# The distance of rank codes to a key's number: an absolute difference on ScalarE in place of an exclusive-or on VectorE

## The chip, the cores and the metric

The kernel runs on one core of one Trainium2 chip. The metric is the time of the whole program on the device in microseconds (us), as the median of several runs; less is better. Of the core's engines, TensorE (PE in the rows) multiplies matrices, VectorE (DVE) and ScalarE (ACT) do elementwise work, GpSimd (POOL) here only issues gathers, and SyncE (SP) issues the other transfers. Each engine runs its own list of instructions in order, and they wait for each other on semaphores.

## What is computed

A small language-model tower over 128 sequences of 128 tokens, 64 features wide: an n-gram embedding, softmax attention, a routed feed-forward block, a second attention block with an MLP, and at the end a product-key attention with 8 heads. The change lies in the last part. In each head every token takes the 16 best of 64 first keys and of 64 second keys, and of the 256 sums of such pairs the 16 best; their softmax weights a sum over rows of a table with 64 x 64 rows. The heart of it in the reference:

```python
sim = jnp.einsum('pbnhd,pkhd->pbnhk', q, pk_keys)
scores, idx = jax.lax.top_k(sim, PK_TOPK)
score = (scores[0][..., :, None] + scores[1][..., None, :]).reshape(b, n, HEADS, PK_TOPK * PK_TOPK)
final_scores, pk_idx = jax.lax.top_k(score, FINAL_TOPK)
final_scores = jax.nn.softmax(final_scores, axis=-1)
k = jnp.einsum('bnhk,bnhkd->bnhd', kv_scores, keys_table[ind])
v = jnp.einsum('bnhk,bnhkd->bnhd', kv_scores, values_table[ind])
```

## The kernel before

Two sequences (256 columns) are a group, and there are 64 groups. One iteration of the main loop has 64 steps and works on three groups at once: the front of the network for group i+2 (`front`), the selection for group i+1 (`select`, `codes`), and the last attention for group i (`back`, `scores`). Each engine's list is written out by hand in that order of steps; no scheduler moves anything. An iteration takes about 187 us, a quarter of it (16 steps) belongs to one dense head.

Of the 8 heads four are gathered: GpSimd fetches the 16 selected rows of the table with indirect transfers (`head_rows`, one transfer per rank), ScalarE scales them (`scalings`, line 706), TensorE sums them (`weighted_sum`, line 1389). The other four are dense: TensorE multiplies all 4096 table rows by a weight that is zero for pairs not selected. Per step it builds scores of two slots of pairs in `pair_ps` (`dense_pairs`, lines 1353 and 1355), ScalarE takes the exponential (`dense`, line 686), and TensorE multiplies by the table (`dense_sum`, line 1366). VectorE supplies masks (`bars_for`, line 897), which compare a rank with a count.

These ranks and counts come from `codes`, once per dense head. At stage 4 of the 16 steps VectorE writes for each token and each of 16 ranks a number `z` = 64 x (key's number) + (a code from 0 to 15; for the first keys minus a count, to which ScalarE adds 16 at line 668). SyncE stores it and loads it back into `distance[d % 2]`, spread so that each of 128 partitions (64 first keys, 64 second keys) sees all 16 x 256 numbers as int16 (`code_transfers`, line 454). Each partition then needs the code of the entry that holds its own key. At stage 11 VectorE takes the exclusive-or of all 4096 numbers with 64 x (the partition's key), line 1033: the entry of the own key becomes its code, from 0 to 16, every other entry is larger. At stage 12 VectorE takes the smallest of the 16 ranks by four halvings (line 1038, "the tree") and writes `code` (line 1044), which SyncE stores and loads back as `rankB` and `countB`; they are used from 12 steps later.

Around that place the lists run like this. ScalarE at stage 11: `b_probs` of the last attention (line 728), `dense` for slot k = 3, `scalings`; then stage 12 with `dense` k = 4, the exponential of the selection (line 652) and `scalings`. VectorE at stages 12 to 15: the tree, `bars_for`, for a gathered head two rounds of one-hot products over 800 columns that give `row_index` (lines 975 to 981), `b_neg` of the last attention (line 1052). TensorE at stage 16 waits for `b_probs` (line 1420), ScalarE for that waits for `b_neg`. In the third dense head's stage 12 ScalarE also has the gelu of the front, with two loads of function tables (lines 623 and 544).

Of the kernel before, what the change touches and what calls it, by code (L numbers as in the profile page):

```python
# [5 lines left out]
ACT = mybir.ActivationFunctionType  # L6
# [64 lines left out]
def constants():  # L71

    c = np.zeros((128, C_COLS), np.float32)
    c[:, C_ID:C_ID + 128] = np.eye(128)
    head = np.arange(DIM) // HEAD_DIM
    c[:DIM, C_BLOCK:C_BLOCK + DIM] = np.where(head[:, None] == head[None, :], 0.0, MASKED)
    c[:, C_IOTA:C_IOTA + PAIRS] = np.arange(PAIRS)
    for n, g in enumerate(GRAMS):
        c[g - 1:, C_GRAM + n] = 1.0 / (len(GRAMS) + 1)
    part = np.arange(128)  # L80
    c[:, C_PART] = part
    c[:, C_EPS] = EPS
    first = part < KEYS
    c[:, C_KEY] = KEYS * (part % KEYS)
    c[:TOP, C_ZBIAS] = TOP
    c[:, C_SIGN] = np.where(first, -1.0, 1.0)
    c[:, C_OFF] = np.where(first, TOP, 0)
    return c
# [23 lines left out]
def tower(nc, x, emb2, emb3, emb4, attn_w, wi_aug, route, wr, br, ws, bs, wo_ffn, bo, qkv_aug, norm_gb,  # L112
          fc1_aug, fc2, bfc2, wq_pk, pk_keys, wq_t, wo, tables_t, const, stage, out):
    ctx = ExitStack()
    with ctx:
# [34 lines left out]
        barred = sb("barred", [128, 128], BF16)  # L150
        causal = sb("causal", [128, 128], BF16)
        sel = sb("sel", [TILE_ROWS, 2, 128], BF16)
        key_bits = sb("key_bits", [128, 1], I16)
        index_all = sb("index_all", [TOK, SEQS + 2 * PAIR, INDEX_COLS], I32)


# [146 lines left out]
        rows_loaded = [sem(f"rows_loaded{r}") for r in range(RING)]  # L303
        scaled_ready, kv_done, kv_copied = sem("scaled_ready"), sem("kv_done"), sem("kv_copied")
        z_ready, zT_ps_ready, zT_ready = sem("z_ready"), sem("zT_ps_ready"), sem("zT_ready")
        z_stored, z_loaded = sem("z_stored"), sem("z_loaded")
        key_score_ready, scoreT_ps_ready, high_ready = sem("key_score_ready"), sem("scoreT_ps_ready"), sem("high_ready")
        resid_ready, mid_ready, pieces_ready = sem("resid_ready"), sem("mid_ready"), sem("pieces_ready")
        pieces_stored, tiles_loaded = sem("pieces_stored"), sem("tiles_loaded")
# [228 lines left out]
        def _(act):  # L538
# [120 lines left out]
            def codes(g, d, stage):  # L659
# [17 lines left out]
                elif stage == 9:  # L677
                    act.wait_ge(resid_ready, n + 1)
                    hold(act, g)
                    copy(pieces[:, 1, :], resid[:, :]).then_inc(mid_ready, 1)  # L680

            def dense(g, d, k):

                act.wait_ge(pair_ps_ready, tile_count(g, d, k))
                hold(act, g)
                nc.scalar.activation(pair_weight[:, k % 2, :], pair_ps[k % 2][:, :], ACT.Exp).then_inc(pair_weight_ready, 1)  # L686
# [65 lines left out]
            def body(i):  # L752
                for t in range(STEPS):
# [19 lines left out]
                        sum_copy(g, q)  # L773
                    if j == 4 and valid(i + 1):
                        select(i + 1, u)
                    g, q, r = scale_at(i, t)
                    if valid(g):
                        scalings(g, q, r)
# [13 lines left out]
        def _(dve):  # L792
# [226 lines left out]
            def codes(g, d, stage):  # L1019
# [6 lines left out]
                elif stage == 9:  # L1026
                    dve.wait_ge(mid_ready, n + 1)
                    hold(dve, g)
                    v.tensor_tensor(pieces[:, 2, :], resid[:, :], pieces[:, 1, :], ALU.subtract).then_inc(pieces_ready, 1)
                elif stage == 11:  # L1030
                    dve.wait_ge(z_loaded, 32 * (n + 1))
                    hold(dve, g)
                    v.tensor_scalar(distance[d % 2], distance[d % 2], key_bits[:, :], None, ALU.bitwise_xor)  # L1033
                elif stage == 12:
                    dve.drain()
                    width = TOP // 2
                    while width:
                        v.tensor_tensor(distance[d % 2][:, 0:width, :], distance[d % 2][:, 0:width, :], distance[d % 2][:, width:2 * width, :], ALU.min)  # L1038
                        dve.drain()
                        width //= 2  # L1040
                    if some(n):
                        dve.wait_ge(code_stored, 16 * n)
                        hold(dve, g)
                    v.tensor_scalar(code[:, :], distance[d % 2][:, 0, :], C[:, C_SIGN:C_SIGN + 1], C[:, C_OFF:C_OFF + 1], ALU.mult, ALU.add).then_inc(code_ready, 1)
# [44 lines left out]
                v.memset(rank_code[:, :, 1, r:r + 1], float(r))  # L1089
            dve.wait_ge(const_loaded, 16)  # L1090
            dve.wait_ge(stage_loaded, 16)
            v.tensor_copy(key_bits[:, :], C[:, C_KEY:C_KEY + 1])
            v.tensor_copy(ident_bf[:, :], ident)
            v.tensor_scalar(barred[:, :], ident, MASKED, None, ALU.mult)
            v.tensor_copy(causal[:, :], stage_sb[:, S_CAUSAL:S_CAUSAL + 128])
# [423 lines left out]
```

## Time and profile before

| | |
|---|---|
| median of 3 runs (lowest, highest) | 12241.06 us (12235.96, 12251.04) |
| the profiled execution, its span | 12260.88 us, 12259.0 us |
| busy: PE, DVE, ACT, POOL | 80%, 76%, 60%, 74% of the span |
| granted TensorE clock, mean | 0.906 of full speed |

The busy shares are averages over a loop in which the limit changes several times per head, so none of them says what a change is worth. The views to read are the chain that ended last, the order of time around stage 11, and the waits. "issue" in them is time in which an engine waited for nothing that the profile shows. Start times are microseconds from the span's start.

### The profile page before, as it was taken

How to read it: one execution, taken by the hardware profiler on the slowest of the kernel's cores; microseconds unless marked ns; L12 is line 12 of the kernel's file. 1: busy time of each engine (PE TensorE's matmuls, PEld its weight loads, DVE VectorE, ACT ScalarE, POOL GpSimd, SP SyncE). 2: the span in 40 equal slices, each digit the busy share in tenths (PEclk: the TensorE clock that was granted, in tenths of full speed). 3: DMA queues.
4: the chain of work that ended last, by engine and by line, in shares of the span. 5: the costliest groups of instructions: out<-in, count | busy, mean ns of one | idle time of the engine just before them, and what ended most of it. 6: DMA issues, size and time to landing. Idle time of an engine off the chain costs nothing.

```text
span 12259.0 us, 263925 instructions
## 1 busy us (share of the span) xinstructions
PE 9865.3 (80%) x52099; PEld 7158.7 (58%) x52099; DVE 9259.5 (76%) x45115; ACT 7308.5 (60%) x23169; POOL 9081.4 (74%) x8651
## 2 busy tenths in 40 slices
PE   6878888888788888887888878887888888887887
PEld 5556555555565555555555556555555555555555
DVE  5777777777777777777777777777777777777776
ACT  4656566565565565665656656566666565665565
POOL 3777777777777777777777777777777777777776
PEclk8999899898998998999999989899999999999898
DMA  5444444444444444444444444444444444444443
GB/s 160 112 112 109 110 106 113 106 114 107 111 110 111 106 111 108 113 108 111 107 111 108 110 108 110 109 109 110 110 110 112 109 110 109 112 109 112 107 110 94
DMA packets 1333278, 1355.75 MB, mean 111 GB/s; under 512 B 277592, under 2 KB 1157180, under 8 KB 1296636
## 3 DMA queue, kind: packets, MB, share of 16 engines
q1 hardware_dynamic: 1053836, 777.94, 25.1%
q0 software_dynamic: 277744, 558.79, 18.7%
q8 instruction: 624, 10.22, 0.4%
q14 instruction: 1074, 8.80, 0.3%
HBM read 1249.56 MB, written 86.13 MB: 109 GB/s over the span
## 4 chain that ended last, share of the span: by engine, by line
DVE 35%; PE 34%; issue 14%; DVEq 8%; POOL 4%; ACT 3%; DMA 2%; ACTq 0%; SPq 0%; POOLq 0%
PE dense_ps L1366 12%; DVE tile_store L1038 5%; DVE onehot L975 4%; DVE onehot L978 4%; PE pair_ps L1353 4%; PE kv_ps L1389 4%; POOL rows L494 3%; PE pair_ps L1355 3%; DVE tile_store L1033 3%; DVE bars L897 2%; DVE pairs L941 2%; PE turn_ps L1411 2%; DVEq L974 2%; DMA tile_store<-z_dram 1%; DVE pos L924 1%
## 5 line engine op out<-in xcount | busy, mean ns | idle before, releaser
L494 POOL DMA_INDIRECT rows<-folded_dram,row_index x8192 | 8619.4, 1052 | 2905.7 <-issue 2767.7
L1366 PE MATMUL dense_ps<-pair_weight,table 128*128 128x256 f32 x16384 | 4665.8, 411 | 2.0 <-ACT pair_weight L686 2.0
L1366 PEld LDWEIGHTS dense_ps<-pair_weight,table 128*128 128x128 f32 x16384 | 3056.7, 208 | 398.0 <-issue 12.4
L686 ACT ACTIVATE pair_weight<-pair_ps 128x512 f32<-128x512 f32 x4096 | 2444.7, 597 | 1264.8 <-PE pair_ps L1355 1107.2
L706 ACT ACTIVATE rows<-rows,weight 128x128 f32<-128x128 f32 x8192 | 2812.9, 395 | 93.4 <-DMA rows<-folded_dram,row_index 82.9
L1353 PE MATMUL pair_ps<-bars,barred 128*128 128x512 bf16 x4096 | 1699.3, 415 | 332.6 <-DVE bars L897 292.6
L1355 PE MATMUL pair_ps<-tile_store,sel 96*128 96x256 bf16 x8192 | 1712.9, 293 | 0.0
L897 DVE TENSOR_TENSOR bars<-rankB,countB 128x1024 bf16<-128x1024 bf16 x2048 | 1404.4, 686 | 44.2 <-issue 10.1
L1355 PEld LDWEIGHTS pair_ps<-tile_store,sel 96*128 96x128 bf16 x8192 | 859.8, 105 | 672.2 <-issue 169.3
L1420 PE MATMUL turn_ps<-C,b_probs 128*128 128x128 f32 x1024 | 328.9, 321 | 1036.3 <-ACT b_probs L728 1016.6
L1389 PE MATMUL kv_ps<-C,rows 128*128 128x128 f32 x8192 | 1066.6, 273 | 0.0
L1389 PEld LDWEIGHTS kv_ps<-C,rows 128*128 128x128 f32 x8192 | 922.1, 141 | 52.2
L728 ACT ACTIVATE b_probs<-turn_ps,b_neg 128x128 f32<-128x128 f32 x1024 | 372.5, 364 | 923.4 <-DVE b_neg L1052 923.3
L1420 PEld LDWEIGHTS turn_ps<-C,b_probs 128*128 128x128 f32 x1024 | 155.3, 152 | 1285.3 <-issue 1222.9
L1353 PEld LDWEIGHTS pair_ps<-bars,barred 128*128 128x128 bf16 x4096 | 445.2, 109 | 569.0 <-issue 435.4
L1038 DVE TENSOR_TENSOR tile_store<-tile_store 128x2048 int16<-128x2048 int16 (+3 forms) x1024 | 674.7, 659 | 77.7 <-issue 0.4
L1052 DVE TENSOR_REDUCE b_neg<-turn_ps 128x1 f32<-128x128 f32 x1024 | 290.3, 283 | 525.9 <-ACT v_rows L540 523.7
L1424 PE MATMUL turn_ps<-v_rows,b_probsT 128*128 128x64 f32 x2048 | 388.5, 274 | 314.6 <-ACT b_probsT L540 309.2
L1424 PEld LDWEIGHTS turn_ps<-v_rows,b_probsT 128*128 128x128 f32 x2048 | 363.3, 205 | 431.7 <-issue 371.9
L1411 PE MATMUL turn_ps<-kvT,x4T_cur 64*128 64x128 f32 x2048 | 565.9, 361 | 0.0
L494 POOL DMA_INDIRECT emb<-in_emb,index_cur x390 | 400.2, 1026 | 207.5 <-issue 118.3
L975 DVE TENSOR_TENSOR onehot<-best_pos,C 128x800 f32<-128x800 uint32 x512 | 509.7, 995 | 44.0
(203 smaller groups left out, 14598.8 us busy)
## 6 DMA issues: line engine op xcount, KB each, us to landing
tile_store<-z_dram SPq DMA_DIRECT2D x512, 512.0 KB
tile_store<-piece_dram SPq DMA_DIRECT2D x2048, 96.0 KB
rows<-folded_dram,row_index POOLq DMA_INDIRECT x8192
rankB<-code_dram SPq DMA_DIRECT2D x2048, 64.0 KB
countB<-code_dram SPq DMA_DIRECT2D x2048, 32.0 KB
piece_dram<-pieces SPq DMA_DIRECT2D x256, 192.0 KB
rows<-in_tables_t SPq DMA_DIRECT2D x16, 1024.0 KB, 6.1
code_dram<-code SPq DMA_DIRECT2D x256, 64.0 KB
```

What stands on the lines that cost most here:

```text
L494: return nc.gpsimd.indirect_dma_start(out=dst, out_offset=None, in_=table, in_offset=bass.IndirectOffsetOnAxis(ap=index, axis=0))
L686: nc.scalar.activation(pair_weight[:, k % 2, :], pair_ps[k % 2][:, :], ACT.Exp).then_inc(pair_weight_ready, 1)
L706: last = nc.scalar.activation(rows[:, q % RING, k, :], rows[:, q % RING, k, :], ACT.Copy, scale=weight[:, h, s, k:k + 1])
L897: v.tensor_tensor(bars[:, k // 2 % 2, :, :], rankB[d % 2][:, jb:jb + 4, :], countB[d % 2][:, k // 4:k // 4 + 1, :].broadcast_to([128, 4, C ...
L975: v.tensor_tensor(onehot[:, :, :], best_pos[:, s, :].unsqueeze(2).broadcast_to(shape), iota.unsqueeze(1).broadcast_to(shape), ALU.is_equal)
L1038: v.tensor_tensor(distance[d % 2][:, 0:width, :], distance[d % 2][:, 0:width, :], distance[d % 2][:, width:2 * width, :], ALU.min)
L1353: mm(ps[:, :], barred[:, :], bars[:, k // 2 % 2, 2 * (k % 2):2 * (k % 2) + 2, :].rearrange("p a t -> p (a t)"), start=True, stop=False)
L1355: last = mm(ps[:, COLS * jh:COLS * (jh + 1)], sel[:, jh, :], tiles[d % 2][:, k, :], start=False, stop=(jh == 1))
L1366: last = mm(dense_ps[:, 0:COLS], table[:, d, 2 * k + jh, :], pair_weight[:, k % 2, COLS * jh:COLS * (jh + 1)], start=(k == 0 and jh == 0), ...
L1389: last = mm(sum_ps, rows[:, q % RING, k, :], ident, start=(k == 0), stop=(k == TOP - 1), is_transpose=True)
L1411: mm(score_ps[p], x4T_cur[:, TOK * s:TOK * (s + 1)], kvT[0:DIM, h, s, :], start=True, stop=False)
L1424: mm(y_ps[p], b_probsT[p][:, :], v_rows[p][:, :], start=True, stop=True).then_inc(y_ps_ready, 1)
```

## The change

The exclusive-or leaves VectorE. ScalarE has a new function `distances`, called at stage 11 behind `dense` and `sum_copy` and ahead of `scalings`: it waits for the loaded numbers, and writes in place the absolute value of (number - 64 x key), with the key's constant now negative and added as the bias. The entry of the own key still becomes its code (0 to 16), any other is at least 48. The tree's first instruction on VectorE waits for the new semaphore `distance_ready` in place of a drain. The 16-bit copy of the constant, `key_bits`, goes away.

```diff
-    c[:, C_KEY] = KEYS * (part % KEYS)
+    c[:, C_KEY] = -KEYS * (part % KEYS)
...
+            def distances(g, d):
+
+                n = DENSE * g + d
+                act.wait_ge(z_loaded, 32 * (n + 1))
+                hold(act, g)
+                nc.scalar.activation(distance[d % 2], distance[d % 2], ACT.Abs, bias=C[:, C_KEY:C_KEY + 1]).then_inc(distance_ready, 1)
...
+                    if t % 16 == 11 and valid(i + 1):
+                        distances(i + 1, t // 16)
                     g, q, r = scale_at(i, t)
...
-                elif stage == 11:
-                    dve.wait_ge(z_loaded, 32 * (n + 1))
-                    hold(dve, g)
-                    v.tensor_scalar(distance[d % 2], distance[d % 2], key_bits[:, :], None, ALU.bitwise_xor)
                 elif stage == 12:
-                    dve.drain()
+                    dve.wait_ge(distance_ready, n + 1)
+                    hold(dve, g)
                     width = TOP // 2
```

VectorE's list in the main loop at stages 11 and 12 of the third dense head, before (`y_sum` is of the last attention, `best_pos` of the selection, `tile_store` is the buffer of `distance`):

```order
L1067 SCALAR_TENSOR_TENSOR y_sum<-turn_ps,b_rsum,y_sum 128x64 [waits y_ps_ready]
L1031 REGISTER_ALU
L1033 TENSOR_SCALAR tile_store<-tile_store,key_bits 128x4096 [waits z_loaded]
L970 MAX_INDEX best_pos<-best,pairs_rest 128x8 x2
L1038 TENSOR_TENSOR tile_store<-tile_store 128x2048
L1038 TENSOR_TENSOR tile_store<-tile_store 128x1024
L1038 TENSOR_TENSOR tile_store<-tile_store 128x512
L1038 TENSOR_TENSOR tile_store<-tile_store 128x256
```

and with the change:

```order
L1072 SCALAR_TENSOR_TENSOR y_sum<-turn_ps,b_rsum,y_sum 128x64 [waits y_ps_ready]
L978 MAX_INDEX best_pos<-best,pairs_rest 128x8 x2
L1043 TENSOR_TENSOR tile_store<-tile_store 128x2048 [waits distance_ready]
L1043 TENSOR_TENSOR tile_store<-tile_store 128x1024
L1043 TENSOR_TENSOR tile_store<-tile_store 128x512
L1043 TENSOR_TENSOR tile_store<-tile_store 128x256
```

The exclusive-or and its wait for `z_loaded` are gone, and the tree has a wait for `distance_ready`.

ScalarE's list at the same place, before:

```order
L686 ACTIVATE pair_weight<-pair_ps 128x512 [waits pair_ps_ready]
L706 ACTIVATE rows<-rows,weight 128x128 x2
L684 REGISTER_ALU
L686 ACTIVATE pair_weight<-pair_ps 128x512 [waits pair_ps_ready]
L649 REGISTER_ALU
L652 ACTIVATE expbest,expsum<-best,negbest 128x16 [waits best_ready]
L652 ACTIVATE expbest,expsum<-best,negbest 128x16
L706 ACTIVATE rows<-rows,weight 128x128 [waits weight_ready,rows_loaded2]
```

and with the change:

```order
L692 ACTIVATE pair_weight<-pair_ps 128x512 [waits pair_ps_ready]
L684 REGISTER_ALU
L686 ACTIVATE tile_store<-tile_store,C 128x4096 [waits z_loaded]
L712 ACTIVATE rows<-rows,weight 128x128 x2
L690 REGISTER_ALU
L692 ACTIVATE pair_weight<-pair_ps 128x512 [waits pair_ps_ready]
L648 REGISTER_ALU
L651 ACTIVATE expbest,expsum<-best,negbest 128x16 [waits best_ready]
L651 ACTIVATE expbest,expsum<-best,negbest 128x16
L712 ACTIVATE rows<-rows,weight 128x128 [waits weight_ready,rows_loaded2]
```

One instruction over 128 x 4096 numbers now stands between `pair_weight` of k = 3 and the scalings of the same step, with the wait for `z_loaded`; everything behind it keeps its order. In the whole program ScalarE has as many loads of function tables as before.

## Rows read from the trace of the kernel before

**Rows 1.** The page: the chain that ended last, by engine, then by line.

```profile
DVE 35%; PE 34%; issue 14%; DVEq 8%; POOL 4%; ACT 3%; DMA 2%; ACTq 0%; SPq 0%; POOLq 0%
PE dense_ps L1366 12%; DVE tile_store L1038 5%; DVE onehot L975 4%; DVE onehot L978 4%; PE pair_ps L1353 4%; PE kv_ps L1389 4%; POOL rows L494 3%; PE pair_ps L1355 3%; DVE tile_store L1033 3%; DVE bars L897 2%; DVE pairs L941 2%; PE turn_ps
```

**Rows 2.** Groups by form: line, engine, operation, tiles, shapes, count | busy us, mean ns | idle before, releaser.

```profile
L1033 DVE TENSOR_SCALAR tile_store<-tile_store,key_bits 128x4096 int16<-128x4096 int16 x256 | 338.9, 1324 | 20.3 <-DMA tile_store<-z_dram 20.1
...
L706 ACT ACTIVATE rows<-rows,weight 128x128 f32<-128x128 f32 x8192 | 2812.9, 395 | 93.4 <-DMA rows<-folded_dram,row_index 82.9 <-issue 0.2
L686 ACT ACTIVATE pair_weight<-pair_ps 128x512 f32<-128x512 f32 x4096 | 2444.7, 597 | 1264.8 <-PE pair_ps L1355 1107.2 <-issue 122.7
...
L590 ACT ACTIVATE scratch<-front_b 128x256 f32<-128x256 f32 x64 | 24.6, 384 | 17.5 <-PE front_b L1235 15.1
```

**Rows 3.** Order of time, ScalarE, then VectorE: a result handed over (start us, duration us).

```profile
6130.34 0.40 ACT L540 ACTIVATE pieces<-resid 128x256 bf16<-128x256 f32 x1
...
6130.89 0.43 DVE L1029 TENSOR_TENSOR pieces<-resid,pieces 128x256 bf16<-128x256 f32 x1 [1.45 <-ACT pieces L540]
```

**Rows 4.** Order of time, ScalarE: the row behind the place of the change, four heads.

```profile
6042.63 0.69 ACT L706 ACTIVATE rows<-rows,weight 128x128 f32<-128x128 f32 x2
...
6088.00 0.69 ACT L706 ACTIVATE rows<-rows,weight 128x128 f32<-128x128 f32 x2
...
6135.56 0.68 ACT L706 ACTIVATE rows<-rows,weight 128x128 f32<-128x128 f32 x2
...
6186.80 0.70 ACT L706 ACTIVATE rows<-rows,weight 128x128 f32<-128x128 f32 x2
```

**Rows 5.** Order of time, VectorE: exclusive-or and tree of minima of the same four heads.

```profile
6043.53 1.50 DVE L1033 TENSOR_SCALAR tile_store<-tile_store,key_bits 128x4096 int16<-128x4096 int16 x1
...
6046.81 2.86 DVE L1038 TENSOR_TENSOR tile_store<-tile_store 128x2048 int16<-128x2048 int16 x4
...
6089.09 1.29 DVE L1033 TENSOR_SCALAR tile_store<-tile_store,key_bits 128x4096 int16<-128x4096 int16 x1
...
6090.99 2.86 DVE L1038 TENSOR_TENSOR tile_store<-tile_store 128x2048 int16<-128x2048 int16 x4
...
6135.61 1.49 DVE L1033 TENSOR_SCALAR tile_store<-tile_store,key_bits 128x4096 int16<-128x4096 int16 x1
...
6137.71 2.86 DVE L1038 TENSOR_TENSOR tile_store<-tile_store 128x2048 int16<-128x2048 int16 x4
...
6188.10 1.29 DVE L1033 TENSOR_SCALAR tile_store<-tile_store,key_bits 128x4096 int16<-128x4096 int16 x1
...
6189.99 2.86 DVE L1038 TENSOR_TENSOR tile_store<-tile_store 128x2048 int16<-128x2048 int16 x4
```

**Rows 6.** Waits: engine, tile and line <- what it waited for: us, times, longest.

```profile
PE turn_ps L1420 <- ACT b_probs L728: 1016.6, 375, 6.1
ACT b_probs L728 <- DVE b_neg L1052: 923.3, 260, 4.8
```

**Rows 7.** Order of time, ScalarE, then TensorE: the third head from its gelu on.

```profile
6092.18 1.28 ACT L623 ACT_TABLE_LOAD   x1 [1.65 <-PE front_b L1285]
...
6095.80 0.41 PE L1424 MATMUL turn_ps<-v_rows,b_probsT 128*128 128x64 f32 x2 [1.55 <-ACT b_probsT L540]
...
6102.47 0.30 PE L1420 MATMUL turn_ps<-C,b_probs 128*128 128x128 f32 x1 [1.68 <-ACT b_probs L728]
...
6103.14 1.03 PE L1366 MATMUL dense_ps<-pair_weight,table 128*128 128x256 f32 x4
...
6111.15 0.61 PE L1190 MATMUL front_a<-C,xn 128*64 128x128 f32 x2 [2.20 <-DVE xn L816]
...
6112.40 1.91 PE L1366 MATMUL dense_ps<-pair_weight,table 128*128 128x256 f32 x4
```

**Rows 8.** Order of time, GpSimd: a gather behind a wait, a gather under an exclusive-or.

```profile
6055.17 0.94 POOL L494 DMA_INDIRECT rows<-folded_dram,row_index  x1 [3.47 <-issue]
...
6089.23 1.96 POOL L494 DMA_INDIRECT rows<-folded_dram,row_index  x1 [0.30 <-issue]
```

More of the change, by code:

```diff
@@ L152, in tower @@
         sel = sb("sel", [TILE_ROWS, 2, 128], BF16)
-        key_bits = sb("key_bits", [128, 1], I16)
         index_all = sb("index_all", [TOK, SEQS + 2 * PAIR, INDEX_COLS], I32)
@@ L305, in tower @@
         z_ready, zT_ps_ready, zT_ready = sem("z_ready"), sem("zT_ps_ready"), sem("zT_ready")
-        z_stored, z_loaded = sem("z_stored"), sem("z_loaded")
+        z_stored, z_loaded, distance_ready = sem("z_stored"), sem("z_loaded"), sem("distance_ready")
         key_score_ready, scoreT_ps_ready, high_ready = sem("key_score_ready"), sem("scoreT_ps_ready"), sem("high_ready")
@@ L1029, in codes @@
                     v.tensor_tensor(pieces[:, 2, :], resid[:, :], pieces[:, 1, :], ALU.subtract).then_inc(pieces_ready, 1)
-                elif stage == 11:
-                    dve.wait_ge(z_loaded, 32 * (n + 1))
+                elif stage == 12:
+                    dve.wait_ge(distance_ready, n + 1)
                     hold(dve, g)
-                    v.tensor_scalar(distance[d % 2], distance[d % 2], key_bits[:, :], None, ALU.bitwise_xor)
-                elif stage == 12:
-                    dve.drain()
                     width = TOP // 2
@@ L1091, in _ @@
             dve.wait_ge(stage_loaded, 16)
-            v.tensor_copy(key_bits[:, :], C[:, C_KEY:C_KEY + 1])
             v.tensor_copy(ident_bf[:, :], ident)
```

## The prediction

> **What bounds the kernel now.** I read the chain that ended last first. It is shared by VectorE (35%) and TensorE (34%), with 3% for ScalarE, and the exclusive-or of line 1033 is itself in it with 3% [rows 1]; its 256 instances took 338.9 us, 2.8% of 12259, so practically every one of them is on the path [rows 1, 2]. In order of time each dense head (16 steps, about 47 us) is first a stretch in which TensorE sets the pace and then, from stage 9, one in which VectorE does: it takes over a result of ScalarE, runs the selection, the exclusive-or, the tree, masks and one-hot products without a pause, and releases TensorE again through `b_neg` and `b_probs`. That second hand-over is the wait of line 1420 for `b_probs`, 1016.6 us, and of `b_probs` for `b_neg`, 923.3 us, near 4 us per head if shared over 256 [rows 6]. So right behind stage 11 ScalarE and TensorE have some microseconds of slack and VectorE has none. What counts is when the tree can start.
>
> **Part 1: what is removed.** 256 exclusive-ors of 1.32 us on VectorE [rows 2]. If nothing took their place the tree would start earlier by 1.29 to 1.50 us in each head [rows 5], 339 us in all. That is the most the change can give on this path.
>
> **Part 2: what is added on ScalarE.** One pass over 4096 numbers per partition. No row has that size or 16-bit input on ScalarE. From PSUM, 512 columns took 597 ns and 256 took 384 ns, so 0.832 ns per column, and a scaling of 128 columns from SBUF with one per-partition operand took 395 ns [rows 2]. That gives 395 + 3968 x 0.832 = 3697 ns, 3.70 us. The bounds are wide: 1.29 us if ScalarE took 16-bit numbers at VectorE's speed for the same tile [rows 5], and some 4.0 us if the pass were a tenth slower per column than the rows. I take 3.70, since all three ScalarE rows fit one slope. 256 x 3.70 is 947 us of new ScalarE work for 339 us taken off VectorE.
>
> The Trainium skill (ScalarE: Activation LUTs, Rules for kernel authors) speaks against this move: simple arithmetic belongs on VectorE, which is up to about three times faster per element on 16-bit data. The traced row of VectorE agrees, at 1.29 us against the estimated 3.70.
>
> **Part 3: when the tree can start.** The new instruction stands where ScalarE now begins the scalings of the step, at 6042.63, 6088.00, 6135.56 and 6186.80 in four successive heads [rows 4]. Its result reaches VectorE 3.70 us later plus a hand-over of 0.15 us (a piece ends at 6130.74, VectorE starts on it at 6130.89) [rows 3], together 3.85 us. Against the tree's start in the same heads [rows 5]:
> - second head: 6046.48 against 6046.81, 0.33 us earlier (VectorE has a normalisation in between here, which hides more);
> - third: 6091.85 against 6090.99, 0.86 later;
> - fourth: 6139.41 against 6137.71, 1.70 later (ScalarE is late here, it has copied `sims`);
> - first of the next group: 6190.65 against 6189.99, 0.66 later.
>
> VectorE itself gets to the tree 1.3 us earlier and now waits there for 1 to 3 us; queued behind that wait are the tree, `code`, the masks, the one-hot products, `b_neg`, and behind those the gathers and TensorE. The sum is 2.89 us per group of 64, 185 us.
>
> **Part 4: the numbers may land late.** The wait for the loads moves to ScalarE's list, ahead of its scalings. VectorE waited 20.1 us for them in all [rows 2]. ScalarE comes to its place 0.05 to 1.3 us ahead of the exclusive-or's start [rows 4, 5], so it will wait more often than VectorE did, and what lands after the place moves the tree by the same amount. Between 0 and 0.3 us per head (77 us); I take 15 us, near the row.
>
> **Part 5: ScalarE's own delay.** Everything behind the place on ScalarE is 3.70 us late: the scalings, the exponentials of `dense`, `b_probsT`. I cost it at nothing, because of the cover named above: 4 us per head in which TensorE waits for VectorE's `b_neg` at line 1420 [rows 6]. The tightest is the third head. Its table load waits 1.65 us for TensorE, so ScalarE is some 2.1 us late behind the gelu; TensorE then waits about 3 us in place of 1.55 at line 1424 and uses up the 1.68 us at line 1420, which itself moves by 0.86 [rows 7]. It just fits. If the cover were gone in that head alone, each further microsecond of lateness would cost 64 us.
>
> **Part 6: GpSimd.** A gather that takes 0.94 us took 1.96 under an exclusive-or [rows 8], so GpSimd gets 1.02 us back per head, 261 us in all. GpSimd holds 4% of the chain [rows 1], mostly at the program's ends; 4% of 261 is 10 us of gain. Elsewhere GpSimd waits: the 3.47 us ahead of one gather end where the one-hot products give the row numbers [rows 8].
>
> The Trainium skill (SBUF — State Buffer, Who interferes with whom) has a rule for it: a VectorE instruction that uses both its ports locks GpSimd out for its whole length, and ScalarE has ports of its own. The two gathers agree with the first half; by this rule alone the change would be a gain, and how large is the third rival's sum.
>
> **The sum.** 185 + 15 - 10 = 190 us. On the profiled execution, 12260.9 us, that is 12451; its time stands 0.16% above the median of the three runs, 12241, and 12241 + 190 = **12431 us**, 1.6% slower.
>
> **Rival 1: the pass is short (faster).** The tree starts on time, summed over four heads, if the pass takes 3.70 - 2.89/4 = 2.98 us; below that the change gains. If ScalarE took two 16-bit numbers per step, 3968 x 0.416 gives 2.05 us in all, 1.65 less per head. The second head would then stop at VectorE's own path, 1.50 earlier, the others would stand at -0.79, +0.05 and -0.99: 3.23 us earlier per group, 207 us, 12034 us. For it: VectorE gains from 16 bits in the same tile [rows 5]. Against it: the three rows of ScalarE lie on one slope, but none has 16-bit input [rows 2]. I give it 0.07.
>
> **Rival 2: the delay goes through on ScalarE and TensorE (much slower).** If the exponentials behind the place, and not the tree, came to set the end in the third and fourth head, these would lose the whole 3.70 us in place of 0.86 and 1.70: 2.84 + 2.00 = 4.84 us per group, 310 us more, 12741 us. For it: the third head's table loads and the thin 1.68 us [rows 7]. Against it: 4 us of cover on average [rows 6]. I give it 0.13.
>
> **Rival 3: GpSimd set the pace all along (faster).** Then its 261 us are gained, 11980 us. For it: a gather takes 0.94 us and the next follows after 0.30, and an iteration has 135 of them [rows 8]. Against it: its share of 4% in the chain, and its waits for VectorE [rows 1, 8]. I give it 0.04.
>
> **Rival 4: TensorE's clock moves (little or no loss).** In the third head a wait of 2.20 us for `xn` is followed by table products that took 1.91 us in place of 1.03, at the lower of the two clock levels, in the stretch where TensorE sets the pace [rows 7]. With two such groups and the pair products beside them that costs about 2.5 us. If ScalarE's delay spreads TensorE's waits, so that the lower clock falls in VectorE's stretch instead, those 2.5 us come back, 160 us: 12271 us. It can also go the other way and cost as much in a head that had no low clock. I give the gain 0.09.
>
> **How the numbers follow.** The forecast has 0.64 (its own range 12350 to 12530: pass of 3.6 to 4.0 us, 0 to 77 us for the landings). That the change does nothing measurable, the ends of these cases meeting near 12241, has 0.03. The range of 12265 to 12640 takes in the forecast, rival 4 and the nearer half of rival 2's chance (the delay goes through in part); left out are rivals 1 and 3, the case of no change, and the rest of rival 2, together 0.2. A measurement of this kernel can tell some 0.2% from no change, 24 us. Faster by more: 0.11 from rivals 1 and 3 and 0.02 from an overshoot of rival 4, 0.13. Within 0.2%: 0.03 and a part of rival 4, 0.05. Slower by more: 0.82.
>
> **What would show it.** Right: the pass on ScalarE at 3.6 to 3.8 us, 256 times; VectorE waiting for it in front of the tree for the shift plus the exclusive-or's time, 1.17 + 2.15 + 3.19 + 1.95 = 8.46 us per group, 541 us in all, and most in the fourth head; the wait at line 1420 about as long as before except in the third head, where it nearly closes; gathers of 1.96 us gone. Wrong: a pass below 3 us (rival 1), TensorE waiting for `pair_weight` in the stretch where it sets the pace (rival 2), a span below before with GpSimd's waits as they were (rival 3), or a granted clock clearly above 0.906 (rival 4).

## The result and the profile after

The changed kernel takes 12438.81 us (median; 12416.95 to 12445.6), against 12241.06: a ratio of 1.0157 [1.0142, 1.0173], 198 us slower where 190 were forecast. The profiled execution has a span of 12437.0 us, 178 more than the profiled one before.

The page of the changed kernel: busy times, then the chain that ended last by engine and by line, then groups (line, engine, operation, tiles, count | busy, mean ns | idle before, releaser):

```profile
PE 9894.4 (80%) x52099; PEld 7147.9 (57%) x52099; DVE 8954.0 (72%) x44858; ACT 8162.5 (66%) x23425; POOL 8725.8 (70%) x8651
...
PE 36%; DVE 25%; issue 12%; ACT 12%; DVEq 5%; DMA 4%; POOL 4%; ACTq 1%; SPq 0%; POOLq 0%
PE dense_ps L1370 13%; ACT tile_store L686 7%; DVE tile_store L1043 5%; PE pair_ps L1357 4%; DVE onehot L986 4%; DVE onehot L983 4%; PE pair_ps L1359 4%; PE kv_ps L1393 3%; POOL rows L493 3%; DMA tile_store<-z_dram 3%; DVE bars L905 2%; PE turn_ps L1415 2%; DVEq L982 1%; DVE pos L932 1%; ACT rows L712 1%
...
L493 POOL DMA_INDIRECT rows<-folded_dram,row_index x8192 | 8271.0, 1010 | 3443.3 <-issue 2819.9
...
L686 ACT ACTIVATE tile_store<-tile_store,C 128x4096 int16<-128x4096 int16 x256 | 949.0, 3707 | 25.7 <-DMA tile_store<-z_dram 24.0
```

Against [rows 1], VectorE fell from 35% to 25% of the chain and ScalarE rose from 3% to 12%. The exclusive-or's 3% has gone and the new pass holds 7%. Of its 256 instances practically all are in the chain again: 949.0 us is 7.6% of the span. So the pass took the exclusive-or's place on the path, at 3707 ns against 1324 [rows 2].

The four heads that answer to [rows 4, 5], in order of time, ScalarE's pass and the first row of the tree by turns (start us, duration us, wait and its releaser):

```profile
6125.64 3.71 ACT L686 ACTIVATE tile_store<-tile_store,C 128x4096 int16<-128x4096 int16 x1
...
6129.49 1.99 DVE L1043 TENSOR_TENSOR tile_store<-tile_store 128x2048 int16<-128x2048 int16 x2 [1.00 <-ACT tile_store L686]
...
6170.45 3.70 ACT L686 ACTIVATE tile_store<-tile_store,C 128x4096 int16<-128x4096 int16 x1
...
6174.30 1.99 DVE L1043 TENSOR_TENSOR tile_store<-tile_store 128x2048 int16<-128x2048 int16 x2 [1.96 <-ACT tile_store L686]
...
6216.48 3.70 ACT L686 ACTIVATE tile_store<-tile_store,C 128x4096 int16<-128x4096 int16 x1
...
6220.32 2.06 DVE L1043 TENSOR_TENSOR tile_store<-tile_store 128x2048 int16<-128x2048 int16 x2 [3.18 <-ACT tile_store L686]
...
6269.82 3.71 ACT L686 ACTIVATE tile_store<-tile_store,C 128x4096 int16<-128x4096 int16 x1 [0.16 <-DMA tile_store<-z_dram]
...
6273.68 1.99 DVE L1043 TENSOR_TENSOR tile_store<-tile_store 128x2048 int16<-128x2048 int16 x2 [1.98 <-ACT tile_store L686]
```

These are the second, third and fourth head and the first of the next group. The hand-over is 0.14 us (6125.64 + 3.71 to 6129.49), and the four waits are 1.00, 1.96, 3.18 and 1.98 us, where 1.17, 2.15, 3.19 and 1.95 were forecast.

The waits of the changed kernel (engine, tile and line <- what it waited for: us, times, longest):

```profile
PE turn_ps L1424 <- ACT b_probs L734: 935.7, 301, 6.0
ACT b_probs L734 <- DVE b_neg L1057: 877.1, 261, 4.8
POOL rows L493 <- DVE row_index L989: 623.4, 70, 73.0
DVE tile_store L1043 <- ACT tile_store L686: 529.3, 256, 4.7
...
PE dense_ps L1370 <- ACT pair_weight L692: 200.0, 251, 2.9
```

Line 1424 here is line 1420 of before: its wait shrank by 81 us and that of `b_probs` by 46 [rows 6], so most of the cover is still there. Two rows are new in size. GpSimd's wait for row numbers was 138.0 us before, so what the gathers lost in busy time (8619.4 to 8271.0 us) turned into waiting. And TensorE's wait for `pair_weight` was 2.0 us.

**Where in a head the time went.** From the start times in the order of time I took two stretches of each head: T, from VectorE's last piece (the `pieces` row of [rows 3]) to the tree's first row, and S, from the first `b_neg` behind the tree to the next head's `pieces` row, in which TensorE sets the pace. Between them lie 12.0 us in the first head (12.3 to 12.4 in e1_spare_pass, e2_no_distance, e4_not_fourth, e5_split, w1_before_fill and x2_none_fill) and 10.5 in the others (only in e7_stage10 11.2 in the third head). Means over the 60 groups in the middle of the program, in us. The last column is the whole length of a group against before (188.75 us), times 64; it agrees with the differences of the spans to within 25 us. The table comes from one profiled execution of each kernel; those of e2_no_distance and of before lie 200 us apart, their medians 151.

| kernel | T: first, second, third, fourth | S: first, second, third, fourth | sums of T, S | x 64 |
|---|---|---|---|---|
| before | 6.59, 8.99, 8.03, 7.00 | 26.20, 26.06, 27.16, 35.32 | 30.6, 114.7 | |
| changed | 7.29, 8.79, 8.73, 8.71 | 25.82, 26.21, 28.09, 34.85 | 33.5, 115.0 | +202 |
| e1_spare_pass | 6.72, 9.02, 8.07, 6.75 | 26.19, 25.82, 29.18, 34.93 | 30.6, 116.1 | +109 |
| e2_no_distance | 5.38, 8.02, 6.85, 5.64 | 25.53, 25.84, 29.42, 35.16 | 25.9, 116.0 | -202 |
| e5_split | 6.19, 8.26, 7.55, 6.73 | 26.33, 26.35, 28.99, 35.14 | 28.7, 116.8 | +34 |
| w1_before_fill | 6.60, 8.87, 8.19, 6.62 | 25.34, 24.04, 27.07, 33.66 | 30.3, 110.1 | -290 |
| w2_after_fill | 7.89, 8.75, 8.60, 9.07 | 25.34, 23.87, 26.85, 32.94 | 34.3, 109.0 | -130 |
| x1_spare_fill | 6.76, 8.93, 8.05, 6.76 | 25.08, 24.24, 28.06, 33.17 | 30.5, 110.6 | -273 |
| x2_none_fill | 5.39, 8.21, 6.51, 5.64 | 25.25, 23.95, 27.04, 34.22 | 25.8, 110.5 | -562 |
| x3_split_fill | 6.74, 8.22, 7.66, 6.66 | 24.81, 23.90, 26.93, 33.38 | 29.3, 109.0 | -451 |

The second line is the result in short: T grew by 0.70, -0.20, 0.70 and 1.71, which is 2.91 us, where the forecast had 2.89. S moved by -0.38, 0.15, 0.93 and -0.47, only 0.23 us in all, but its parts are not small. The third head's 0.93 is where the experiments lead.

### The profile page after: what moved, and what is told of

The parts are those of the page before. It is cut to its first block, busy times and chain, and to the rows that moved or that the text cites. A ratio compares the mean times of both kernels' runs of the same rounds, so it can differ in the third digit from the quotient of the medians.

```text
span 12437.0 us, 263912 instructions
## 1 busy us (share of the span) xinstructions
PE 9894.4 (80%) x52099; PEld 7147.9 (57%) x52099; DVE 8954.0 (72%) x44858; ACT 8162.5 (66%) x23425; POOL 8725.8 (70%) x8651
## 4 chain that ended last, share of the span: by engine, by line
PE 36%; DVE 25%; issue 12%; ACT 12%; DVEq 5%; DMA 4%; POOL 4%; ACTq 1%; SPq 0%; POOLq 0%
PE dense_ps L1370 13%; ACT tile_store L686 7%; DVE tile_store L1043 5%; PE pair_ps L1357 4%; DVE onehot L986 4%; DVE onehot L983 4%; PE pair_ps L1359 4%; PE kv_ps L1393 3%; POOL rows L493 3%; DMA tile_store<-z_dram 3%; DVE bars L905 2%; PE turn_ps L1415 2%; DVEq L982 1%; DVE pos L932 1%; ACT rows L712 1%
## 5 line engine op out<-in xcount | busy, mean ns | idle before, releaser
L493 POOL DMA_INDIRECT rows<-folded_dram,row_index x8192 | 8271.0, 1010 | 3443.3 <-issue 2819.9
L686 ACT ACTIVATE tile_store<-tile_store,C 128x4096 int16<-128x4096 int16 x256 | 949.0, 3707 | 25.7 <-DMA tile_store<-z_dram 24.0
```

Source lines behind the costliest of these rows:

```text
L493: return nc.gpsimd.indirect_dma_start(out=dst, out_offset=None, in_=table, in_offset=bass.IndirectOffsetOnAxis(ap=index, axis=0))
L686: nc.scalar.activation(distance[d % 2], distance[d % 2], ACT.Abs, bias=C[:, C_KEY:C_KEY + 1]).then_inc(distance_ready, 1)
```

## The experiments

The kernel before took 12235.36 us (median) beside the e1 to e4 kernels, 12241.66 beside w1, w2, e5 and e7, and 12245.61 beside x1 to x3.

### ScalarE's delay alone, and VectorE's relief alone

e1_spare_pass keeps the exclusive-or on VectorE and puts the new pass on ScalarE at the same place, over a spare buffer:

```diff
+            def spare_pass(g, d):
+
+                act.wait_ge(z_loaded, 32 * (DENSE * g + d + 1))
+                hold(act, g)
+                nc.scalar.activation(spare[:, :, :], spare[:, :, :], ACT.Abs, bias=C[:, C_KEY:C_KEY + 1])
```

> The exclusive-or stays on VectorE. ScalarE makes in addition a pass of the same size (128 x 4096 int16, absolute value with a bias) over a spare buffer at stage 11, with the wait for the loaded numbers, and nobody waits for its result. Main theory (only the start of the tree counts, ScalarE's own delay lies under the wait for b_neg): 12241 to 12275 us. Rival (the delay of ScalarE goes through to TensorE): most of the change's loss comes without any later tree, 12350 us or more. TensorE waits for pair_weight by some 200 us in all under both, since it did with the change.

Measured: 12365.64 us, ratio 1.0108 [1.0091, 1.0125]. A pass for which nobody waits costs 130 us, which lies in the rival's range. That is not what my part 5 says.

e2_no_distance does the reverse:

```diff
-                    v.tensor_scalar(distance[d % 2], distance[d % 2], key_bits[:, :], None, ALU.bitwise_xor)
```

> The exclusive-or is left out and nothing takes its place, so the codes are meaningless; the wait for the loaded numbers stays on VectorE. Main theory (VectorE is on the path at stage 11 in every head): the tree starts 1.29 to 1.50 us earlier in 256 heads, 339 us less, 11900 to 11960 us. Rival (the exclusive-or was mostly hidden, the path was a parallel one): 12150 us or more. GpSimd's rival would give 261 us less, 11980 us; its idle time behind waits tells whether it set the pace.

Measured: 12084.6 us, ratio 0.9879 [0.9863, 0.9896]. All four trees start earlier (T falls by 1.2, 1.0, 1.2 and 1.4), but only 151 us come out: the time lies between the theory's span and the rival's, and both missed. In both kernels S of the third head is 2.0 to 2.3 us longer than before, and the stretch between T and S in the first head 0.3 to 0.4; elsewhere S moved by 0.7 at most, downward. What is different there the windows show, in four kernels: busy time of each engine in the piece of a third head ahead of the product of `xn` (line 1190 of before), then in the piece behind it. The column behind POOL is TensorE's granted clock as a share of full speed, where 1.00 is 2.4 GHz and the lower level 1.2 GHz is 0.5.

Before, two third heads:

```profile
5913.62:5923.31 9.69, 6.80 (x29) 4.62 (x29) 8.63 (x60) 5.85 (x18) 7.25 (x9) 0.82 0.47 119
5923.31:5940.33 17.02, 16.14 (x93) 12.38 (x94) 11.05 (x70) 12.04 (x40) 13.06 (x14) 1.00 0.33 82
6101.46:6111.15 9.69, 5.33 (x29) 3.74 (x30) 8.63 (x60) 5.82 (x18) 7.25 (x9) 0.93 0.50 125
6111.15:6130.89 19.74, 18.86 (x93) 14.06 (x94) 11.07 (x71) 12.18 (x40) 15.16 (x16) 0.86 0.31 77
```

e1_spare_pass, two third heads:

```profile
5959.72:5969.41 9.69, 6.28 (x34) 4.37 (x33) 8.63 (x60) 5.80 (x18) 7.25 (x9) 0.94 0.62 128
5969.41:5989.58 20.17, 19.09 (x94) 14.37 (x97) 11.08 (x70) 12.53 (x40) 15.41 (x16) 0.86 0.30 74
6342.45:6352.13 9.68, 6.20 (x32) 4.20 (x32) 8.62 (x60) 5.80 (x18) 7.24 (x9) 1.00 0.47 121
6352.13:6369.48 17.35, 16.27 (x94) 12.69 (x97) 11.06 (x70) 12.41 (x40) 13.56 (x13) 1.00 0.29 70
```

e2_no_distance, one:

```profile
5812.92:5822.80 9.88, 5.69 (x29) 3.75 (x30) 8.71 (x60) 5.82 (x18) 7.44 (x9) 0.98 0.51 125
5822.80:5841.26 18.46, 17.41 (x91) 13.28 (x94) 11.06 (x70) 12.16 (x40) 14.19 (x15) 0.92 0.34 81
```

The changed kernel, two:

```profile
6184.78:6194.46 9.68, 5.38 (x30) 3.74 (x30) 8.62 (x59) 5.82 (x18) 7.24 (x9) 1.00 0.46 115
6194.46:6211.81 17.35, 16.31 (x93) 12.37 (x94) 11.14 (x71) 12.29 (x40) 13.39 (x14) 1.00 0.33 81
5799.76:5809.44 9.68, 5.38 (x30) 3.74 (x29) 8.62 (x59) 5.82 (x18) 7.24 (x9) 1.00 0.48 124
5809.44:5828.13 18.69, 17.81 (x93) 13.49 (x94) 11.14 (x70) 12.28 (x40) 14.42 (x15) 0.91 0.27 68
```

The first piece ends when VectorE has `xn`, and it lasts 9.7 us whether the clock in it is 0.82 or 1.00: a low clock there costs nothing. In the second piece TensorE sets the pace, for nearly the same products (91 to 94): 17.0 to 17.4 us at 1.00, 18.5 to 18.7 at 0.91 to 0.92, 19.7 to 20.2 at 0.86. The kernel before mostly had its low clock in the first piece. There it fell behind a wait for `b_probs`, 1.85 us long in the first of these heads. In the edited kernels TensorE's waits ahead of that place are of other lengths, and the low clock that reaches into the second piece begins in the wait for `xn` ahead of it (in all these heads of e1_spare_pass and e2_no_distance) or up to 1.4 us behind that wait (in most of the changed kernel's).

The same reading over the 60 third heads of each kernel (second piece: mean length of those with the full clock throughout, of the others, of all; then the mean time at the lower level in it), in us:

| kernel | full clock | some low clock | all | at the lower level |
|---|---|---|---|---|
| before | 17.06 (48 heads) | 19.15 (12) | 17.47 | 0.86 |
| e1_spare_pass | 17.40 (13) | 20.06 (47) | 19.48 | 4.27 |
| e2_no_distance | none | 19.54 (60) | 19.54 | 5.06 |
| changed | 17.22 (19) | 18.96 (41) | 18.41 | 2.68 |

So within one kernel, too, a third head with a low clock in its second piece is about 2 us longer. Each microsecond at the lower level lengthens the piece by about half a microsecond, from head to head in all four kernels. As an estimate, the clock in this one piece takes 64 x 3.41 x 0.49, some 107 of e1_spare_pass's 130 us, and 64 x 4.20 x 0.5, some 134 us, out of what e2_no_distance could have gained. That TensorE's waits bring the low clock is not shown by this; the fillers below test it.

### Half a pass, and three heads of four

e3_half_pass is the changed kernel with ScalarE's pass over ranks 0 to 7 only:

```diff
-nc.scalar.activation(distance[d % 2], distance[d % 2], ACT.Abs, ...
+nc.scalar.activation(distance[d % 2][:, 0:TOP // 2, :], distance[d % 2][:, 0:TOP // 2, :], ACT.Abs, ...
```

> The changed kernel with the pass over ranks 0 to 7 only (128 x 2048, estimated 1.99 us in place of 3.71); the other ranks keep their raw numbers, so the codes are meaningless. Main theory: the tree starts 1.72 us earlier in three heads and 1.17 earlier in the second, where VectorE's own path ends last: 6.3 us per group less, 12030 us (12000 to 12070), faster than the kernel before. Rival (the loss comes from ScalarE's load as such): half of the loss stays, about 12340 us.

Measured: 12086.79 us, ratio 0.9871 [0.9855, 0.9888]. A line of its trace (duration ns: shortest, median, longest):

```profile
L686 ACT ACTIVATE tile_store<-tile_store,C x256: 1992/2001/2055, 168.6 to 11975.9; 128x2048 int16<-128x2048 int16 x128
```

On a straight line between 12086.79 us at 2.00 us per pass and 12438.81 at 3.71, the pass would cost nothing (12235 us) at 2.72 us, near the 2.98 of my first rival. The slope of that line is 206 us of time per us of pass; four trees in 64 groups would give 256 if each waited for the pass at both ends. So the time does hang on the length of the pass, and the rival fell on that length alone. The 12086.79 us are 17 above the span of the expectation.

e4_not_fourth gives the fourth head, which lost most, its exclusive-or back, and ScalarE makes no pass there:

```diff
+ACT_RANKS = (16, 16, 16, 0)
...
+                elif stage == 11 and ACT_RANKS[d] < TOP:
+                    dve.wait_ge(z_loaded, 32 * (n + 1))
+                    hold(dve, g)
+                    first = TOP - ACT_RANKS[d]
+                    v.tensor_scalar(distance[d % 2][:, 0:first, :], distance[d % 2][:, 0:first, :], key_bits[:, :], None, ALU.bitwise_xor)
```

> The changed kernel, but in the fourth dense head of each group VectorE keeps the exclusive-or and ScalarE makes no pass. Main theory: the fourth head cost 1.70 us in the order of time and carries most late landings, so 109 to 130 us come back, 12300 to 12335 us. Rival (each head costs the same quarter of the loss of 198 us): 12390 us.

Measured: 12405.57 us, ratio 1.0137 [1.012, 1.0154], only 33 us below the changed kernel. The theory's 12300 to 12335 missed, and the rival's 12390 is nearer. The fourth tree did start earlier, as expected (T 7.01 against 8.71, its head's period 1.5 us shorter), but the first and third head grew by 0.4 and 0.7 us (the second shrank by 0.3), the first mostly between T and S, the third again in S (28.82 against 28.09). In the third head's second piece the lower level has 3.52 us against 2.68, which at half a microsecond each is 0.4 us, about half of its growth. Why the rest and the first head's part came is not shown.

### TensorE's waits filled

To take the clock out of play I gave TensorE something to do in its long waits: products with weights of zero into the open accumulation of `dense_ps`, which add nothing.

```diff
+FILL = {16: 11, 32: 6, 48: 2, 0: 8, 2: 4, 150: 3}
...
+            def fill(t):
+
+                for _ in range(FILL.get(t, 0)):
+                    mm(dense_ps[:, 0:COLS], nil[:, :], table[:, 0, 0:2, :].rearrange("p a d -> p (a d)"), start=False, stop=False)
```

The numbers are steps and counts; 150 stands for a place ahead of the product of `xn`. w1_before_fill is the kernel before with it, w2_after_fill the changed kernel (with three at step 46 in place of two at 48).

> The kernel before, with idle matrix products on TensorE where it waits at the end of VectorE's stretch: zero weights added to the open sum in dense_ps (11, 6, 2 and 8 ahead of the transposes of b_probs in the four heads, 4 at step 2 and 3 ahead of the transposes of xn at step 50; 0.43 us each at full clock). The output is unchanged. Theory (the low clock behind these waits costs time in TensorE's stretches, 9.3, 4.9, 0.9 and 14.9 us of it per head before): the granted clock goes above 0.97 and the time falls by 5 to 11 us per group, to 11550 to 11900 us. Rival (the low clock is harmless): 12241 us or more, by what the products delay.

> The changed kernel with the same idle products (3 ahead of line 1428 at step 46 in place of 2 at step 48, where its waits are). Theory: with the clock out of play in both, the change costs what the later start of the tree costs, 2.91 us per group as read in the two profiles: this kernel stands 150 to 220 us above w1_before_fill. Rival (the loss of the change is the clock's): the two stand within 60 us.

Measured: 11990.28 us for w1_before_fill, ratio 0.9792 [0.9775, 0.9808], and 12141.28 for w2_after_fill, 0.992 [0.9902, 0.9937]. The cores line of w1_before_fill and groups of its page:

```profile
core 0: 11992.2 us, clock 0.968
```

```profile
L1369 PE MATMUL dense_ps<-pair_weight,table 128*128 128x256 f32 x16384 | 4284.3, 384 | 2.4 <-ACT pair_weight L688 2.4
...
L1432 PE MATMUL dense_ps<-table,nil 128*128 128x256 f32 x4278 | 1164.3, 425 | 294.8 <-issue 294.6
```

TensorE does 1164 us more and the kernel is 2.1% faster: the clock rose from 0.906 to 0.968 and the table products from 411 ns to 384. It is less than was forecast (11550 to 11900); the gathers, below, can be why. The windows of the third heads agree: with the fillers in, 299 of 300 second pieces (w1_before_fill, w2_after_fill and the three kernels below) have the full clock throughout, and their means are 17.1 to 17.4 us. So TensorE's waits do bring the low clock, and the low clock does cost time. With the clock nearly out of play the change costs 12141.28 - 11990.28 = 151 us. T grows by 1.29, -0.12, 0.41 and 2.45 us there, 4.0 in a group; S gives 1.1 back, and the stretch between them in the first head 0.4.

Then the same fillers in three kernels whose times the trees alone do not explain:

> The exclusive-or stays on VectorE, ScalarE makes an extra pass of 3.7 us over a spare buffer at stage 11, for which nobody waits, and TensorE's waits are filled with idle matmuls as in w1_before_fill (11990.28 us). Without the fillers the spare pass cost 130 us. The clock theory: those 130 us were TensorE's lower clock in the third dense head and not ScalarE's delay itself, so with the waits filled the pass costs 0 to 25 us: 11990 to 12015. The rival, that ScalarE's delay goes through by itself: 100 us or more: 12090 to 12125.

> The exclusive-or is left out and nothing put in its place (the kernel scores with the wrong distances), with the idle matmuls of w1_before_fill. Without them this saved 151 us, though the four trees started 1.2, 1.0, 1.2 and 1.4 us earlier, which is 4.7 us in a group and 302 in the program. The clock theory: the third head's TensorE stretch took the other half back, so with the waits filled the whole 302 us comes out: 11990 - 302 = 11690 (11650 to 11760). The rival, that something other than the clock ends the wait half of the time: 11830 to 11850, the same 151 us as without.

> The ranks are shared: ScalarE takes the absolute difference for 10, 12, 9 and 5 of the 16 ranks of the four heads, VectorE the exclusive-or for the others (the output is unchanged), with the idle matmuls of w1_before_fill. Without them the split gave 12270.59, though its trees started 1.9 us per group earlier than in the kernel before. The clock theory: 64 groups by 1.9 us come out, 11990 - 122 = 11870 (11830 to 11920), which beats every kernel so far. The rival, that the split's gain is lost to something else: 11990 or more.

| edit | without fillers | with fillers | against before | against w1_before_fill |
|---|---|---|---|---|
| spare pass on ScalarE | 12365.64 | 12016.86 | +130 | +27 |
| exclusive-or left out | 12084.6 | 11706.48 | -151 | -284 |
| ranks shared (e5, below) | 12270.59 | 11831.95 | +29 | -158 |
| the change | 12438.81 | 12141.28 | +198 | +151 |

The clock theory gave 0 to 25, -302 and -122 us for the first three, its rival 100 or more, -151 and 0. The numbers lie near the theory (27 is just above its span, 158 above its 122). But there is a rival here that these three runs do not exclude: GpSimd. The gathers of w1_before_fill, then of x2_none_fill:

```profile
L496 POOL DMA_INDIRECT rows<-folded_dram,row_index x8192 | 8641.1, 1055 | 2624.4 <-issue 2528.4
...
L496 POOL DMA_INDIRECT rows<-folded_dram,row_index x8192 | 8400.5, 1025 | 2595.2 <-issue 2502.0
```

GpSimd leaves 0.305 us between two gathers even when it waits for nothing (the median in every kernel), and 8192 of them are 2499 us: nearly all of the idle time in these rows. Its idle time above that, per group in the middle of the program, was 5.5 us before and 14.3 in the changed kernel. With the fillers it is 0.9 in w1_before_fill, 0.7 in x1_spare_fill, 0.4 in x2_none_fill and 0.1 in x3_split_fill, and only w2_after_fill keeps 8.9. In those four GpSimd hardly stops, and a group cannot be shorter than its gathers:

| kernel | GpSimd busy | rest of the span | busy against w1_before_fill | time against w1_before_fill |
|---|---|---|---|---|
| w1_before_fill | 9094.6 | 2897.6 | | |
| x1_spare_fill | 9112.7 | 2887.0 | +18 | +27 |
| x2_none_fill | 8851.0 | 2867.8 | -244 | -284 |
| x3_split_fill | 8978.0 | 2848.6 | -117 | -158 |

Most of each difference is GpSimd's own time. Its share of the chain is 4, 25, 6 and 51% in these four, so in w1_before_fill and x2_none_fill another path ends at about the same time. That has three consequences. w1_before_fill stopped at 11990 us where GpSimd was nearly full. The 284 us of x2_none_fill need the exclusive-or's hold on the gathers to be gone, and not only an earlier tree. And the 27 us of x1_spare_fill can be small because a later ScalarE hides under the gathers. What carries the share of the clock in e1_spare_pass is therefore the estimate of 107 us from its own windows, with which the 103 us that the fillers took off agree, and not the fillers alone. The 151 us between w2_after_fill and w1_before_fill would be more if GpSimd did not hold the latter back.

A second reading in x1_spare_fill, its waits:

```profile
PE dense_ps L1379 <- ACT pair_weight L695: 168.6, 197, 2.5
```

TensorE waits there for `pair_weight` nearly as long as in the changed kernel (200.0 us), and yet only 27 us are lost. I had named this wait as the sign of rival 2. In e1_spare_pass, where GpSimd does not set the pace, the same wait is 149.0 us, and of its 130 us the clock leaves some 23. So this wait is mostly not a loss.

### Sharing the ranks, and a stage earlier

The trees alone would let a shorter pass on ScalarE be free. e5_split shares the 16 ranks of each head. It is built like e4_not_fourth, with `ACT_RANKS = (10, 12, 9, 5)`: ScalarE takes so many ranks of the four heads, VectorE the exclusive-or for the others. e7_stage10 calls `distances` a step earlier:

```diff
-                    if t % 16 == 11 and valid(i + 1):
+                    if t % 16 == 10 and valid(i + 1):
```

> The distance is shared by rank: ScalarE makes the absolute difference for the last 10, 12, 9 and 5 of 16 ranks in the four heads, VectorE the exclusive-or for the others at the same time; the output is unchanged. By the rows of before the tree starts 0.63, 0.87, 0.60 and 0.38 us earlier than before the change: 2.5 us per group, 160 us, 12080 us if nothing else moves. The third head's low clock moved by the change, by the spare pass and by leaving the exclusive-or out alike (1 to 2 us per group later), so 12110 to 12210 us is likelier; still faster than the kernel before.

> The changed kernel with ScalarE's pass one step earlier, at stage 10. Theory (the start of the tree counts): the numbers land 0.4 to 2.0 us ahead of the old place, so the pass starts and ends 0.9 to 1.3 us earlier and 150 to 250 us come back, 12190 to 12290 us. Rival (ScalarE's delay now falls into TensorE's stretch, ahead of b_probs and the exponential of k = 3, and delays y_sum, which VectorE waits for): as slow as the change, 12400 us or more.

Measured: 12270.59 us for e5_split, 1.0022 [1.0009, 1.0036], where 12110 to 12210 were expected, and 12266.43 for e7_stage10, 1.0022 [1.0011, 1.0033], inside its span. The split starts the trees 1.9 us per group earlier than before and the third head's S takes 1.8 of it back; with fillers it gains 158 us. Its 11831.95 us is the fastest here of the kernels that compute the same as before: 0.9663 [0.9647, 0.968]. The chain of x3_split_fill by line, and its gathers:

```profile
POOL rows L497 48%; PE dense_ps L1387 4%; POOL emb L497 2%; DVE tile_store L1058 2%; DMA tile_store<-z_dram 1%; PE kv_ps L1410 1%; DVE onehot L990 1%; DVE onehot L993 1%; PE pair_ps L1374 1%; PE pair_ps L1376 1%; PE dense_ps L1450 1%; PE turn_ps L1432 1%; DVE bars L912 1%; DMA z_dram<-zT 1%; DVEq L989 0%
...
L497 POOL DMA_INDIRECT rows<-folded_dram,row_index x8192 | 8493.8, 1037 | 2578.5 <-issue 2501.3
```

Here GpSimd's gathers hold 48% of the chain and wait for row numbers hardly at all: GpSimd has become the bound. Against w1_before_fill T is only 1.0 us per group shorter (64 us), S 1.1 us and the first head's stretch between them 0.4, so the 158 us are not the trees' alone. The gathers got cheaper (1037 ns against 1055) and GpSimd's busy time fell by 117 us; what the earlier trees add to that, no run takes apart.

e7_stage10 says what is left of the change if the pass is early. Its pass and its wait:

```profile
L686 ACT ACTIVATE tile_store<-tile_store,C 128x4096 int16<-128x4096 int16 x256 | 949.2, 3708 | 375.0 <-DMA tile_store<-z_dram 374.7
```

A step earlier the loads have mostly not landed, so ScalarE waits 374.7 us for them with its list standing. The trees still start later than in the kernel before (T is 32.7 us in a group), and a shorter S (112.1) gives it back, with 0.7 us more between them in the third head. 172 us of the change's loss are gone, but nothing is gained over before. The landings hold a part of its chain: DMA has 16%.

## Why the prediction was right, and where not

**The path.** Right, and it carries the result: when the tree can start. Forecast 2.89 us per group, measured 2.91, with each head within 0.2 us (-0.33, 0.86, 1.70, 0.66 against -0.20, 0.70, 1.71, 0.70). VectorE waited 529 us where 541 were forecast.

**Part 2, the pass.** 3697 ns forecast, 3707 measured, 256 times. Rival 1 fell with it.

The Trainium skill (ScalarE: Activation LUTs, What ACT_TABLE_LOAD costs) gives 280 ns + 0.833 ns per column for an activation with a pointer as bias, so 3692 ns here; the trace agrees within 15 ns.

**Part 4, the landings.** ScalarE waited 24.0 us, VectorE had waited 20.1 [rows 2]. The 15 us in the sum are not seen as such; 4 us is what that row grew by.

**Part 5, ScalarE's own delay at nothing.** This is the step that failed. The cover I named is real: the wait at line 1420 is mostly still there, and in the third head the waits came near what was worked out (2.69 us in place of 1.55 at line 1424, where about 3 were forecast, though 1.55 and the lateness of 2.05 make 3.6; and 0.95 left of 1.68 at line 1420, in the head whose tree starts at 6174.30):

```profile
6180.02 0.41 PE L1428 MATMUL turn_ps<-v_rows,b_probsT 128*128 128x64 f32 x2 [2.69 <-ACT b_probsT L539]
...
6185.78 0.30 PE L1424 MATMUL turn_ps<-C,b_probs 128*128 128x128 f32 x1 [0.95 <-ACT b_probs L734]
```

But the cover hides a delay and not what the delay does to TensorE's clock. e1_spare_pass shows 130 us for the same delay, of which some 107 are the lower clock in the third head's second piece; with the fillers 27 us are left. In the changed kernel the price was partly repaid: the third head's S grew by 0.93 us (60 us in 64 groups), the first and fourth head's shrank by 0.38 and 0.47 (54 us), and less of it was at the lower clock level (8.4 and 12.7 us of their S, before 9.3 and 14.9). The total came out at 198 for 190 because these terms nearly cancel. My working had not foreseen that, so this part of the agreement is luck.

**Rival 4, the clock.** I had it as a gain of 160 us with a chance of 0.09, and added that it could go the other way. The other way was the right one for the third head, and it deserved its own price and chance. The mean clock rose from 0.906 to 0.915, which by my own sign would have spoken for the gain: the mean does not tell where in a head the low clock falls.

**Part 1.** "Practically every one of them is on the path" holds for the chain, yet leaving the 339 us of exclusive-ors out gave 151 us, and 284 with the fillers, where GpSimd's shorter gathers had a large part. What a row has in the chain did not tell what its removal brings.

**Rival 2.** Not seen as I built it: the exponentials did not come to set the end, and T accounts for the loss. Its sign, TensorE waiting for `pair_weight`, did appear (200.0 us), but with 149.0 us of it e1_spare_pass lost only some 23 us beside the clock.

**Part 6 and rival 3, GpSimd.** The gathers got 348 us shorter (8619.4 to 8271.0), more than the 261 forecast, and waited 485 us longer for row numbers. Whether the 10 us of gain came cannot be told from this. Rival 3 fell for this kernel: had GpSimd set the pace, its 348 us would have come out. It was nearer than its 0.04 says, though: once the fillers had taken 2.1% off the kernel before, GpSimd had almost no wait left.

## What to carry to other kernels

When work moves from the engine on the path to one that is slower at it, cost the handed-over result first (when can the next instruction on the path start), head by head in the order of time; here that one number was nearly the whole loss (186 of 198 us). Then look where a shift of any engine's list moves TensorE's waits: a low clock in a stretch that another engine ends is free, the same low clock a few microseconds later costs 2 to 3 us per head, and edits that "cost nothing" or "must gain" came out over 100 us wrong because of it. Before believing a measured gain or loss of 1% in such a loop, split the stretches in which TensorE sets the pace into those with and without a low clock, and measure the edit again with TensorE's waits filled. Then look whether the filling has made another engine the bound, as GpSimd was here: its pace hides and adds effects as the clock did.

## What was unexpected in the hardware

- 1164 us more of TensorE work, with zero weights, in its waits made the program 251 us faster, with a granted clock of 0.968 in place of 0.906.
- ScalarE takes 16-bit integers from SBUF at the same rate as 32-bit numbers from PSUM: 2001 ns for 2048 columns and 3707 for 4096, 0.833 ns per column, where [rows 2] give 0.832 from PSUM.
- GpSimd issued its 8192 gathers with 0.305 us between two of them even when it waited for nothing, 2499 us in all. So with 76% of the span busy it was already the bound in x3_split_fill.
- A gain of 1.5 us in the fourth head (e4_not_fourth) came with 1.1 us more in two other heads: in this loop the effects of edits do not add up.
